# Top-8 value gathers: a wait for the landed tile ahead of every second one

**Trace summary.** How to read it: one execution, slowest core, us unless ns; L and a number is a source line. 1 busy time by engine, 2 the same in 40 slices (tenths; PEclk the granted TensorE clock), 3 DMA queues, 4 the chain that set the end, 5 groups by cost and what they waited for, 6 DMA issues and landing times. The chain is left out here.

```text
span 2242.1 us, 31998 instructions
## 1 busy us (share of the span) xinstructions
PE 1925.5 (86%) x10624; PEld 1309.6 (58%) x10624; DVE 1566.6 (70%) x3762; ACT 1228.3 (55%) x2527; POOL 608.2 (27%) x802
## 2 busy tenths in 40 slices
PE   7999889997899994799999999987986767666698
PEld 5666644444677773588888878875933433333433
DVE  4555457776288886399999999984066666666488
ACT  3333457654455542588888888861044555545465
POOL 2222137676012222000000000000045555555121
PEclk9999989997899997799999999997587988888799
DMA  2000020000300000000000000004011111112100
GB/s 86 28 28 28 0 83 10 20 10 10 94 10 11 20 10 5 18 2 6 16 6 1 15 6 6 1 15 181 0 27 41 44 38 47 47 47 57 49 24 24
DMA packets 34759, 65.80 MB, mean 29 GB/s; under 512 B 8534, under 2 KB 19806, under 8 KB 33846
## 3 DMA queue, kind: packets, MB, share of 16 engines
q1 hardware_dynamic: 26422, 47.16, 6.2%
q0 software_dynamic: 8192, 16.79, 2.9%
HBM read 51.34 MB, written 12.58 MB: 29 GB/s over the span
## 5 line engine op out<-in xcount | busy, mean ns | idle before, releaser
L2828 PE MATMUL tk_to_act<-tk_keys,tk_xT 128*128 128x512 f32 x512 | 260.6, 659 | 111.8 <-ACT tk_scores L2596 95.0
L2163 DVE SCALAR_TENSOR_TENSOR pk_level<-pk_sums,pk_least 128x1024 f32<-128x1024 f32 x256 | 321.6, 1276 | 22.8 <-ACT pk_sums L2071 21.6
L2071 ACT ACTIVATE pk_sums<-pk_sum 128x512 f32<-128x512 f32 x512 | 278.7, 602 | 94.5 <-PE pk_sum L2290 92.1
L2522 POOL DMA_INDIRECT tk_values<-top_keys_values,tk_index x256 | 242.3, 946 | 305.1 <-DVE tk_index L2683 227.1
L2298 PE MATMUL pk_weights<-product_keys_early_ident,pk_level 128*128 128x128 f32 x2048 | 269.6, 275 | 26.3 <-DVE pk_level L2163 24.3
L2298 PEld LDWEIGHTS pk_weights<-product_keys_early_ident,pk_level 128*128 128x128 f32 x2048 | 225.9, 141 | 52.9 <-DVE pk_level L2163 33.8
L2828 PEld LDWEIGHTS tk_to_act<-tk_keys,tk_xT 128*128 128x128 f32 x512 | 102.2, 209 | 250.8 <-issue 125.6
L2596 ACT ACTIVATE tk_scores<-tk_to_act 128x1024 f32<-128x1024 f32 x128 | 128.7, 1019 | 211.1 <-remote 116.1
L1737 PEld LDWEIGHTS er_outs<-experts_early_w,er_hT 128*128 128x128 f32 x1024 | 134.0, 192 | 59.7 <-issue 56.4
L1156 PE MATMUL ml_outs<-experts_early_we,ml_xT 128*128 128x512 f32 x320 | 161.1, 631 | 3.5 <-DVE ml_r L1013 3.5
L2681 DVE MAX8 tk_best<-tk_scores 128x8 f32<-128x4096 f32 x32 | 141.1, 4410 | 32.8 <-ACT tk_scores L2596 21.5
(11 more groups left out here) (415 smaller groups left out, 3719.0 us busy)
## 6 DMA issues: line engine op xcount, KB each, us to landing
tk_scores<-top_keys_compress SPq DMA_DIRECT2D x1, 4096.0 KB
tk_values<-top_keys_values,tk_index POOLq DMA_INDIRECT x256
att_x_proj<-x_first SPq DMA_DIRECT2D x4, 512.0 KB
att_x_res<-x_first SPq DMA_DIRECT2D x4, 512.0 KB, 4.4
x_after_attention<-att_y SPq DMA_DIRECT2D x4, 512.0 KB, 4.9
experts_early_w<-experts_w SPq DMA_DIRECT2D x2, 1024.0 KB
x_after_attention<-ml_y SPq DMA_DIRECT2D x8, 256.0 KB, 2.0
experts_ahead_x<-x_after_attention SPq DMA_DIRECT2D x8, 256.0 KB, 3.0
```

What stands on the lines that cost most here:

```text
L2071: act.activation(sums[:, n % SUMS, half * HALF:(half + 1) * HALF], bank[:], ACT.Copy).then_inc(S.free.sem, 1)
L2163: dve.scalar_tensor_tensor(level[:, n % LEVELS, :], sums[:, n % SUMS, :], least[:, t % 2, h:h + 1], sums[:, n % SUMS, :], ALU.is_ge, ALU.m ...
L2522: pool.indirect_dma_start(out=values[:, slot, k, :], out_offset=None, in_=c["values"], in_offset=bass.IndirectOffsetOnAxis(ap=index[slot][ ...
L2828: ins = pe.matmul(bank[:, half * HALF:(half + 1) * HALF], xT[:, b, at * P:(at + 1) * P], keys[:, first:first + HALF], start=True, stop=True)
```

**Old kernel.**

| | us |
|---|---|
| median of 3 runs | 2242.72 |
| profiled execution, its time | 2244.02 |
| its span | 2242.1 |
| first gather to last gather of the stage | 1651.63 to 2077.82 |
| POOL busy with the 256 gathers | 242.3 |
| PE busy with the score matmuls (L2828), idle before them | 260.6, 111.8 |
| MAX8 / FIND_INDEX8, mean of one | 4.41 / 4.42 |

**Computes.**

```python
Q = jnp.einsum('bsd,bdr->bsr', x, shared_compress)
scores = jnp.einsum('bsr,nr->bsn', Q, K) / math.sqrt(K.shape[1])
topk_scores, topk_idx = jax.lax.top_k(scores, kk)      # kk = 8, K: 4096 x 128
weights = jax.nn.softmax(topk_scores, axis=-1)
selected_V = V[topk_idx]
output = jnp.einsum('bskd,bsk->bsd', selected_V, weights)
```

**Patch.** Ahead of the gathers of tile t, for even t from 2 on, GpSimd waits until all eight gathers of tile t-1 have signalled their completion. Nothing else differs.

```diff
+    LANDED_EVERY = 2
...
             def gather(t):
                 slot = t % SLOTS
                 pool.wait_ge(index_ready, t + 1)
                 after(pool, mixed, t + 1 - SLOTS)
+                if t > 0 and t % LANDED_EVERY == 0:
+                    before = t - 1
+                    pool.wait_ge(gathered[before % SLOTS], 16 * TOP * (before // SLOTS + 1))
                 for k in range(TOP):
                     pool.indirect_dma_start(
                         out=values[:, slot, k, :], out_offset=None, in_=c["values"],
...
```

**Predicted.** No engine was taken as always busy: the stage's rhythm of 56.1 us per four tiles set the time. At 49.9 us instead, 6.2 us less for each of about seven groups gave 43 us: about 2200 us, range 2170 to 2248.

**After the run.** New time over old: 0.9883, so faster.

The kernel took 2214.68 us (median of 10 runs) against 2240.98 us of the kernel before: ratio 0.9883, 95% interval 0.9858 to 0.9909, so 26.3 us or 1.2% less, clear of the noise. The profiled execution took 2209.64 us with a span of 2207.8 us, 34.3 us less than the span before. Of these, 24.6 us lie in the stage (first MAX8 to the start of the last tile's close: 448.2 to 423.6 us), 7.0 us ahead of it and 2.7 us behind it, where nothing changed.

A forecast was written before the change was run, and what follows sets the result against it.

The forecast's parts named there:

- the main cause: Stage that scores keys and gathers values: VectorE and ScalarE stand on "remote", GpSimd idles 14.40 us; pauses before each second tile remove this.
- a starved transfer, perhaps of instructions: What VectorE and ScalarE wait for on "remote", 112.8 and 116.1 us in all; gets through only once the gathers pause.
- The sum: GpSimd's four tiles: 40.0 us gathers, 1.9 root, 8 pauses, so 49.9 in place of 56.1 us; about seven groups save 43 us.
- a stall of 14.40 us: GpSimd's idle time between bursts of four tiles, as no index comes while VectorE stands; the change should take it away.
- two pauses of 4 us: GpSimd's added waits ahead of each second tile, perhaps 4 us each, twice in four tiles, estimated from 4.08 us.
- The way to slower: Pause too short, stalls stay; one unhidden pause, about 3 us, lengthens each of seven bursts: 2264 us; chance of slower 0.16.
- a burst of four tiles: GpSimd's gathers: issued back to back, 1.25 us each, 10.0 us a tile; bursts start 56.1 us apart.

**Why the prediction was right, and where it fell short.**

**The direction and the main cause.** The forecast was faster, by about 43 us, to 2200 us; measured were 26.3 us less, 2214.68 us, inside the stated range of 2170 to 2248 us. The main cause stands: while GpSimd issued gathers without a gap, VectorE and ScalarE stood on something late and GpSimd then ran out of indices, and a pause ahead of each second tile shortened that. GpSimd's idle time for an index fell from 96.1 to 47.7 us. With the gathers replaced by plain loads issued from SyncE, which leave out the choice of rows and move more bytes per us, the stall was gone altogether and the kernel took 2114.39 us (one run). With the pause made by two small operations in place of the wait for landing it took 2190.52 us. So the pause in GpSimd's issuing gives the gain, and the landing itself isn't needed for it.

**What was late.** The prediction guessed at a starved transfer, perhaps of instructions. It was TensorE's signal: a product that by the profile ended at 1841.64 us was counted at 1858.71 us, 17.07 us late, and only the gathers' queue moved data meanwhile. Without GpSimd's gathers the same counts came 0.01 to 0.02 us after the end. So the wait that the change shortens was read rightly, and what it is a wait for was not.

**The size.** The sum was that per four tiles a stall of 14.40 us goes and two pauses of 4 us come: 6.2 us less. Both terms were off. A pause added 2.0 us (2.3 us in place of the usual 0.3), so two cost about 4 us and not 8. But the stall didn't go: between tiles 8 and 28 the gathers' rhythm went from 56.0 us for four tiles (1757.06 to 2037.04 us, five rounds) to 52.0 us (1744.65 to 2004.56), 4.0 us less. With 4.0 us of pauses added, some 8 us of stall were saved and about 6 us were left, on the mean of rounds that weren't alike: they took 52.8, 53.6, 56.2, 51.2 and 46.1 us, the third as long as before and the last without a stall. The step that failed is that a pause at every second tile takes the whole stall away in every round. That the time came out near the forecast is partly luck, for the two errors offset each other: with pauses of 2.0 us and no stall left, the same sum would have given 10.2 us for each of seven rounds, about 71 us in all. With the pause lengthened to 4.1 us, VectorE's waits on the late signals fell from 94.9 to 53.4 us and GpSimd waited for no index any more, but then its own pauses set the pace, and the kernel took 2202.57 us.

**The way to slower.** It was said that a pause too short for what starves would leave the stalls and add its own length. That is half of what happened with the pause kept only ahead of tiles 2, 6, 10 and so on: streams of three tiles still ended in the full stall, and the kernel took 2245.17 us, no different from before (ratio 1.0012, 0.9987 to 1.0036). The prediction took a burst of four tiles as issued back to back, but the root for the norm, which GpSimd takes once in four tiles, already made a gap of 2.29 us behind the burst's first tile. With half the pauses the root fell into the stall, and the pause only replaced that gap. What helped was a further break, so that no more than two tiles run on end.

**What stays open.** Three kernels with pauses of 2.3 to 2.45 us took 2214.68 us (wait for landing), 2197.42 us (the wait and a small memset behind it) and 2190.52 us (two small operations, no wait). GpSimd's idle time for an index goes with them, 47.7, 25.0 and 17.5 us, but why the signals leave it idle less in the latter two isn't shown. Seven of their ten rounds of four tiles between tiles 8 and 28 took less than 47 us, near the 45.9 us that GpSimd's own work and pauses add up to (40.0, 1.9 and 4.0 us), and the last round of the change, without any added operation, took 46.1 us too; so it may be how the tiles fall into step, and that wasn't tested. The small memset alone, without a pause, took 2239.82 us, no measurable gain. Where on its way the signal is held isn't in the trace either. As the profile models the ends of products, it can't tell a late result from a late count. Plain DMAs from GpSimd weren't tried.

**What to carry to other kernels.**

When two engines are released in the same moment by "remote" and every product that they need has long ended, compare the end of the producer with the time at which its semaphore was counted, before looking for a missing buffer or a slow load. Gathers that GpSimd issues back to back for tens of us can hold up other engines through late signals: here four tiles took 56.0 us, where GpSimd's own work is 41.9 us, and they took 39.4 us in the kernel without its gathers. So break the stream every 20 us or so (two tiles here; three, 30 us, ended in the full stall), by a pause of 2 to 2.5 us, and try work in place of a wait. Count the breaks that the stream already has, for a pause that only replaces one of them gained nothing here. A longer pause frees the signals better, but GpSimd must have the time: here 4.1 us made it the slowest engine of the stage.

**What the runs showed of the hardware.**

- TensorE's semaphore updates came up to 18.49 us after the modelled end of the product in the kernel before, while GpSimd issued indirect DMAs. In the stall shown it was 17.07 us, and TensorE began and ended a later product meanwhile (1849.23 to 1853.01 us). Once freed, held updates came 0.06 us apart (1858.71, 1858.77, 1858.83 us).
- The largest delay of a mix's count went down with the pauses: 18.49 us before, 17.23 us with the change, 12.90 us with two small operations in place of the wait, 9.30 us with pauses of 4.1 us, and 0.01 us without gathers by GpSimd.
- ScalarE's updates were not held: its copy ended at 1849.17 us, the count came at 1849.19 us and TensorE started at 1849.23 us, in the middle of the stream.
- TensorE, which had stood 5.87 us for that copy, took 3.78 us for its next chunk in place of 1.88 us; the granted clock from 1849 to 1853 us was 0.50, its lower level of 1.2 GHz. Over the stage the granted clock was 0.86 before, 0.87 with the change and 0.97 without gathers by GpSimd, so part of what that last kernel gained may be clock.
- In the full stalls ahead of tiles 12, 16, 20, 24 and 28 of the kernel before, the held update came 3.9 to 4.1 us after the end of the last gather (1854.65 to 1858.71 us in one); others came in the middle of a stream, as at 1848.13 us.
- The same bytes by SyncE's queue, at 64 in place of 47 GB/s on average over all transfers of the stage, held up nothing that the waits show.
